# Mixer normalisation: shifts added by PE in PSUM and written by channel by ScalarE

**Trace summary.** The page is one execution under the profiler, slowest core; times in us unless marked ns, Lnnn a source line. Parts: engine busy times, 40 slices in busy tenths (PEclk is TensorE's granted clock), DMA queues, the critical chain, the costliest instruction groups (busy, mean ns, idle before and its releaser), DMA issues. The chain is left out here.

```text
span 2090.0 us, 31211 instructions
## 1 busy us (share of the span) xinstructions
PE 1741.2 (83%) x11293; PEld 1329.0 (64%) x11293; DVE 1389.6 (66%) x3309; ACT 876.3 (42%) x1573; POOL 831.9 (40%) x870
## 2 busy tenths in 40 slices
PE   7878999799979996884347999999999730997998
PEld 4456776577757775663236877777887500885776
DVE  4556896688767886772887787878531157457774
ACT  1222443244324441441645564646576343115553
POOL 1210454225522453255001545454588566004544
PEclk8868998799989997995568999999999965998999
DMA  4000011101111111022422657566667460541111
GB/s 144 20 23 20 22 62 35 61 11 53 53 40 34 33 43 33 23 65 75 124 39 59 173 148 181 147 172 154 181 173 183 90 193 22 162 142 36 42 50 61
DMA packets 237636, 176.68 MB, mean 85 GB/s; under 512 B 81212, under 2 KB 231716, under 8 KB 237356
## 3 DMA queue, kind: packets, MB, share of 16 engines
q1 hardware_dynamic: 208968, 145.00, 23.6%
q0 software_dynamic: 18432, 27.54, 6.2%
q10 hardware_dynamic: 10084, 2.15, 0.5%
HBM read 133.39 MB, written 41.26 MB: 84 GB/s over the span
## 5 line engine op out<-in xcount | busy, mean ns | idle before, releaser
L1403 PE MATMUL ps<-late,w 128*128 128x256 f32 x1536 | 360.4, 385 | 2.9 <-ACT late L1571 2.9
L1403 PEld LDWEIGHTS ps<-late,w 128*128 128x128 f32 x1536 | 285.1, 192 | 39.5 <-ACT late L1571 5.3
L1298 POOL DMA_INDIRECT acc<-late,token_index x96 | 166.7, 1736 | 232.5 <-DVE late L1738 206.9
L579 POOL TENSOR_TENSOR numerators<-numerators,eps_kv_sum 128x272 f32<-128x272 f32 x64 | 48.7, 761 | 416.2 <-DVE numerators L1011 415.6
L1571 ACT ACTIVATE late<-ps,b_columns 128x256 f32<-128x256 f32 x384 | 158.7, 471 | 123.5 <-PE ps L1403 122.9
L1289 POOL DMA_INDIRECT gathered<-hrow,token_index x96 | 100.7, 1049 | 123.1 <-DMA token_index<-idx_dram 94.5
L949 DVE TENSOR_REDUCE key_max<-ps 128x8 f32<-128x512 f32 x128 | 82.3, 684 | 92.8 <-PE ps L700 92.6
L1738 DVE TENSOR_SCALAR late<-ps,gathered,inverse_sums 128x256 f32<-128x256 f32 x96 | 47.7, 538 | 133.0 <-PE ps L1427 128.4
L766 PEld LDWEIGHTS ps<-kv_blocks,query_featuresT 128*128 128x128 f32 x1024 | 122.9, 197 | 1.2 <-issue 1.0
L766 PE MATMUL ps<-kv_blocks,query_featuresT 128*128 128x34 f32 x1024 | 123.3, 277 | 0.0
L861 ACT ACTIVATE query_featuresT<-ps 128x512 f32<-128x512 f32 x128 | 75.4, 589 | 79.1 <-PE ps L756 79.1
(11 more groups left out here) (333 smaller groups left out, 4203.0 us busy)
## 6 DMA issues: line engine op xcount, KB each, us to landing
w<-in_L_ffn_W_dram SPq DMA_DIRECT2D x48, 1024.0 KB, 6.2
toeplitz_reversed<-kernel_dram SPq DMA_DIRECT2D x32, 512.0 KB, 3.9
w<-in_L_ffn_W_dram SPq DMA_DIRECT2D x48, 256.0 KB, 7.0
x_tiles<-in_L_attn_query_dram SPq DMA_DIRECT2D x16, 512.0 KB, 4.2
x_again<-in_L_attn_query_dram SPq DMA_DIRECT2D x16, 512.0 KB, 4.0
acc<-x_again SPq DMA_DIRECT2D x16, 512.0 KB, 2.9
hrow<-expert_in SPq DMA_DIRECT2D x16, 512.0 KB, 2.9
x_all<-acc SPq DMA_DIRECT2D x16, 512.0 KB, 8.3
```

Source lines behind the costliest of these rows:

```text
L1298: pool.indirect_dma_start(out=acc, out_offset=bass.IndirectOffsetOnAxis(idx[:, e // EG % 2, e % EG, t:t + 1], 0), in_=y[:, e % 3, t, :], i ...
L1403: m = pe.matmul(ps[HID[n % 3]][:, j % 2 * CAP:(j % 2 + 1) * CAP], w1[:, e % NW, j // 2 * KH + k, j % 2 * P:j % 2 * P + P], xgT[:, e % 2, k ...
```

**Starting point.**

- time, median of 3 runs: 2103.74 us (2103.74 to 2106.94)
- the profiled execution's own time: 2091.82 us
- its span: 2090.0 us
- busy, whole span: PE 83%, DVE 66%, ACT 42%, POOL 40%
- first normalisation by ScalarE: 1697.9 us
- last shift ends: 1771.4 us
- first matmul of the convolution: 1772.75 us
- one unit in steady state (products at 1731.05, 1740.83, 1750.60 us): 9.78 us
- busy per 10 us, 1720 to 1750 us: DVE 8.6, ACT 4.0 to 4.6, POOL 8.9 to 9.0, PE 0
- granted PE clock, 1700 to 1770 us: 0.50

**Task.**

```python
h = _layernorm(x) * (1 + ca) + sa            # the part the change rewrites
x = x + ga * _L1_attn_ref(h, A_log, B, C, D) # causal convolution per channel

def _layernorm(x, axis=-1, eps=1e-05):
    m = jnp.mean(x, axis=axis, keepdims=True)
    v = jnp.var(x, axis=axis, keepdims=True)
    return (x - m) / jnp.sqrt(v + eps)
```

**Patch.** VectorE now multiplies every group by its row of scales; Pool keeps gates, powers and shifts of the rows of statistics. PE copies each scaled group to PSUM with a matmul by the identity and adds the row of shifts with a second matmul, of a row of ones with the row of shifts; a group takes two banks. ScalarE copies the sum from PSUM to h3 by channel, two groups behind its normalisation. The banks of the taps move from 6 and 7 to 4 and 5, and the buffers `at` come free by PE's sum.

```diff
-            TAPS = (6, 7)
+            SUMS = ((0, 1), (6, 7))
+            TAPS = (4, 5)
...
             def pool_norm():
...
-                    if u >= 1:
-                        pool.wait_ge(normal, 2 * u)
-                        pool.wait_ge(ld_scale[(2 * u - 1) // BG], 32)
-                        xn = at[:, (2 * u - 1) % NA]
-                        pool.tensor_tensor(xn, xn, view(ca_row[:, (2 * u - 1) // BG, :], [0, G], [1, D]), ALU.mult).then_inc(half_scaled, 1)
+            def pe_norm():
+                for g in range(NG):
+                    pe.wait_ge(scaled, g + 1)
+                    pe.wait_ge(ld_scale[g // BG], 32)
+                    if g >= 2:
+                        pe.wait_ge(h3_part, g - 1)
+                    for half in range(2):
+                        bank = ps[SUMS[g % 2][half]]
+                        pe.matmul(bank[:, :], c.ident[:, :], at[:, g % NA, 2 * half:2 * half + 2, :].rearrange("p t d -> p (t d)"), start=True, stop=False)
+                        m = pe.matmul(bank[:, :], c.ones[0:1, :], view(sa_row[0:1, g // BG, :], [0, 2], [1, D]), start=False, stop=True)
+                    m.then_inc(summed, 1)
 
             def act_norm():
+                def keep(g):
+                    if g == 0:
+                        act.wait_ge(st_taps, 16)
+                    act.wait_ge(summed, g + 1)
+                    for half in range(2):
+                        m = act.activation(view(h3[:, :, :], [1, 2], [NT, D], at=g * G + 2 * half),
+                                           ps[SUMS[g % 2][half]][:, :].rearrange("p (t d) -> p t d", t=2), ACT.Copy)
+                    m.then_inc(h3_part, 1)
+
                 for g in range(NG):
...
-                        act.activation(ps[ROWS + b][:, 0:D], ca_row[:, b, :], ACT.Copy)
-                        act.activation(ps[ROWS + b][:, D:2 * D], sa_row[:, b, :], ACT.Copy).then_inc(rows_kept, 1)
+                        act.activation(ps[ROWS + b][:, 0:D], ca_row[:, b, :], ACT.Copy).then_inc(rows_kept, 1)
                     act.wait_ge(shifts, u + 1)
                     if g >= NA:
-                        act.wait_ge(h3_part, g - NA + 1)
+                        act.wait_ge(summed, g - NA + 1)
...
                     m.then_inc(normal, 1)
-                act.wait_ge(h3_done, 1)
+                    if g >= 2:
+                        keep(g - 2)
+                for g in range(NG - 2, NG):
+                    keep(g)
 
             def dve_norm():
...
-                def shift(g):
-                    if g == 0:
-                        dve.wait_ge(st_taps, 16)
-                    m = dve.tensor_tensor(view(h3[:, :, :], [1, G], [NT, D], at=g * G), at[:, g % NA], bank_row(g // BG, 1), ALU.add)
-                    m.then_inc(h3_part if g < NG - 1 else h3_done, 1)
...
                     if u:
-                        g = 2 * u - 2
-                        xn = at[:, g % NA]
-                        dve.wait_ge(rows_kept, g // BG + 1)
-                        dve.wait_ge(normal, g + 1)
-                        chain(dve.tensor_tensor(xn, xn, bank_row(g // BG, 0), ALU.mult))
-                        shift(g)
-                        dve.wait_ge(half_scaled, u)
-                        shift(2 * u - 1)
+                        for g in (2 * u - 2, 2 * u - 1):
+                            xn = at[:, g % NA]
+                            dve.wait_ge(rows_kept, g // BG + 1)
+                            dve.wait_ge(normal, g + 1)
+                            dve.tensor_tensor(xn, xn, bank_row(g // BG), ALU.mult).then_inc(scaled, 1)
```

More of the change, by code:

```diff
@@ L1865, in mixer @@
         ld_gate, ld_scale, ld_acc, ld_taps = sems("ld_mix_gate", B), sems("ld_mix_scale", B), sems("ld_mix_acc", NG), sems("ld_taps", NR)
-        gated, aggr, rows_kept, shifts, normal, half_scaled, h3_part = (
-            sem(n) for n in ("gated", "mix_aggr", "mix_rows_kept", "mix_shifts", "mix_normal", "half_scaled", "h3_part"))
-        h3_done, cleared = sem("h3_done"), sem("banks_cleared")
+        gated, aggr, rows_kept, shifts, normal, scaled, summed = (
+            sem(n) for n in ("gated", "mix_aggr", "mix_rows_kept", "mix_shifts", "mix_normal", "mix_scaled", "mix_summed"))
+        h3_part, cleared = sem("h3_part"), sem("banks_cleared")
         taps_summed, taps_copied, st_taps = sem("taps_summed"), sem("taps_copied"), sem("st_taps")
@@ L1885, in mixer, with bank_row @@
             ROWS = 2
-            TAPS = (6, 7)
-            def bank_row(b, kind):
-                return view(ps[ROWS + b][:, kind * D:kind * D + D], [0, G], [1, D])
+            SUMS = ((0, 1), (6, 7))
+            TAPS = (4, 5)
+            def bank_row(b):
+                return view(ps[ROWS + b][:, 0:D], [0, G], [1, D])
             def sp_norm():
@@ L1900, in sp_norm @@
                         sp.dma_start(sa_row[:, b, :], everyone(mod1[b, SA, :])).then_inc(ld_scale[b], 16)
-                sp.wait_ge(h3_done, 1)
+                sp.wait_ge(h3_part, NG)
             def pe_taps():
@@ L1924, in pool_norm @@
                 pool.wait_ge(c.pool_step.sem, c.pool_step.up())
-                for u in range(-1, NU + 1):
+                for u in range(-1, NU):
                     for g in (2 * u + 2, 2 * u + 3):
@@ L1936, in pool_norm @@
                         pool.tensor_tensor(rs[:, u % 2, 2, :], rs[:, u % 2, 2, :], rs[:, u % 2, 1, :], ALU.mult).then_inc(shifts, 1)
-                    if u >= 1:
-                        pool.wait_ge(normal, 2 * u)
-                        pool.wait_ge(ld_scale[(2 * u - 1) // BG], 32)
-                        xn = at[:, (2 * u - 1) % NA]
-                        pool.tensor_tensor(xn, xn, view(ca_row[:, (2 * u - 1) // BG, :], [0, G], [1, D]), ALU.mult).then_inc(half_scaled, 1)
-                pool.wait_ge(h3_done, 1)
-            def act_norm():
+                pool.wait_ge(h3_part, NG)
+            def pe_norm():
[9 more added lines that the diff above has]
+                    m.then_inc(summed, 1)
+            def act_norm():
+                def keep(g):
[6 more added lines that the diff above has]
+                    m.then_inc(h3_part, 1)
                 for g in range(NG):
@@ L2001, in mixer @@
             act_taps()
+            pe_norm()
             act_norm()
@@ L2028, in pe_program @@
         def pe_program():
-            pe.wait_ge(h3_done, 1)
+            pe.wait_ge(h3_part, NG)
             pe.wait_ge(cleared, 1)
@@ L2084, in dve_program @@
             step = c.dve_step
-            dve.wait_ge(h3_done, 1)
+            dve.wait_ge(h3_part, NG)
             for bank in (0, 1):
```

**Forecast.** ScalarE was to pace the normalisation at 64 to 69 us against 73.6 us; startup waits of 4 to 5 us and 2 us of gaps, less 2 us from a warm convolution, left 0 to 6 us gained: 2100.5 us, range 2092 to 2109.

**Effect.** The kernel now needs 2.9% more time.

The changed kernel takes 2163.22 us (median of 4 runs, 2161.36 to 2163.83), the kernel before 2103.74 us (median of 4 runs, one more than in the table above, 2098.50 to 2106.94): ratio 1.0289, 95% interval 1.0265 to 1.0313, 59.5 us slower.

The account below looks back on a forecast made before the run.

Parts of the forecast that it names:

- eight per unit make 6.9 us at full clock, so PE nearly fits: PE in the normalisation: four 512-column fp32 matmuls per group, about 0.86 us streaming each, 6.9 us per eight-tile unit.
- The way to slower that was named: PE in the normalisation: gaps between groups keep its clock at 0.5, about 2125 us; slower by over 0.2% had 0.18.
- the forecast's 13.7 us: PE in the normalisation: time of a unit's eight matmuls if the clock stays at 0.5, against 9.78 us a unit before.
- VectorE lost its shifts and ceased to pace: VectorE in the normalisation: loses 30.3 us of shifts, gains eight products of 1.22 us; unit falls to about 6.1 us.
- 0.95 to 1.1 us forecast from VectorE's rows: ScalarE's 512-column eviction to h3 by channel: 0.59 us contiguous, plus VectorE's strided-write surcharge of 0.7 ns per element.
- ScalarE would also have been the pacing engine: Normalisation: ScalarE, with 4.0 us of normalising and four evictions per unit, paces at 7.9 to 8.5 us a unit.
- 64 to 69 us of work: ScalarE's normalising and evictions in all, against 73.6 us from its first normalisation to the last shift before.
- 4 to 5 us of startup waits and 2 us of gaps: Normalisation: losses expected to eat most of the gain from ScalarE's pacing; PE's cold start costs some 4 us.
- The 2 us forecast for a convolution that starts with PE at full clock: Convolution after the normalisation: PE enters it warm, worth some 2 us.
- the 0 to 6 us that it gave: Whole kernel: summed gain of the change, 3 us likeliest; faster by over 0.2% had 0.40.

**Why the prediction was wrong.**

The forecast was 2100.5 us, a small gain; 2163.22 us was measured, 59.5 us above the kernel before.

**The main cause: one-row matmuls held PE's clock at half for the whole stage.** The change adds the row of shifts with a matmul that uses 1 of 128 rows. With it in every second place, PE (TensorE) was busy 10.00 of every 10 us at a granted clock of 0.50 (1.2 GHz), one 512-column fp32 matmul took 2.0 us, and the 64 of them took 128 us. The stage, from the first matmul of the taps to the first of the convolution, grew from 96.2 to 156.2 us. With the same sum formed by all 128 rows of the identity and the shift (128 rows of ones gave much the same stage, 88.2 us), the clock rose to 1.00, a matmul took 0.86 us, ScalarE's wait for PE fell from 71.4 to 3.6 us, and the stage took 87.8 us instead of 156.2. That kernel ran in 2092.76 us against 2099.64 us for the kernel before on the same chip, ratio 0.9961 (0.9932 to 0.9991). So the restructuring gains 8.4 us of its stage (96.2 to 87.8, one trace each), and the one row loses 68.4 us.

**The step that failed** was "eight per unit make 6.9 us at full clock, so PE nearly fits" (eight matmuls for a unit of eight tiles, four for a group). It took the full clock for granted to an engine that is kept busy. The row behind it was a matmul of the taps, which has 128 rows, and whose clock rose some 4 us after PE's start. The figure is right for such matmuls: with 128 rows on both sides a group took 3.4 us. It didn't carry over to the one-row shape, of which the trace of before held none. The Trainium skill, in TensorE: Matmul & The Clock Gate, Part 1, says that a hardware block sets the clock by how busy PE has been recently and that sustained activity releases it. If busy is read as the profile's busy share, this trace should show full clock; it shows 0.50 at a share of 1.00 for nearly 130 us, and the measurement decides: busy in the trace isn't enough.

The trace of the kernel before already held such a stretch, with no one-row matmul in it (window, length, busy time of PE, PE's weight loads, VectorE, ScalarE and Pool, granted clock, DMA share, GB/s):

```profile
110.00:120.00 10.00, 9.92 (x44) 7.85 (x43) 2.62 (x5) 2.80 (x5) 1.89 (x1) 0.50 0.08 18
```

PE worked there on matmuls of 128 rows with only 8 columns, of 64 rows with 256 columns and of 128 rows with 128 columns. It had started at 106.9 us after 6.7 us of idle time and was counted as busy 9.92 of the 10 us, with the clock at half. So one-row matmuls are not the only ones that go with it.

**The way to slower that was named** had the right place and the wrong reason. It said that gaps between groups would keep the clock at 0.5 and give about 2125 us. There were no gaps in the changed kernel. With the shift left out PE did have gaps, and the clock was 0.83, 1.00, 0.97 and 0.69 in the four stretches of 10 us from 1720 to 1760 us: it fell at times and rose again. The sum was wrong too: 13.7 us a unit of eight tiles against 9.78 us makes 31 us over eight units, about 2135 us and not 2125. And 16.0 us a unit was measured. A matmul with all 128 rows took 1.7 us at the low clock, which gives the forecast's 13.7 us; the mixture with one-row matmuls took 2.0 us.

**The start wasn't it either.** With PE kept busy up to the first group the one-row stream ran at full clock for 19 us, then fell to half without any idle time of PE before; that kernel still took 2155.08 us.

**What was right.** VectorE lost its shifts and ceased to pace. ScalarE's write by channel costs more than a contiguous one: 1.05 us in the changed kernel, within the 0.95 to 1.1 us forecast from VectorE's rows, against 0.59 us. The Trainium skill, in SBUF — State Buffer, Specifications (TRN2), says that an access which crosses to a new 16-byte line pays a penalty; channels here lie 256 bytes apart, and this agrees with it. ScalarE would also have been the pacing engine, as forecast: with the full-row shift it was busy 10.00 of 10 us, and took 65.4 us from its first normalisation (1705.3 us) to the end of its last eviction (1770.7 us), where 64 to 69 us of work were forecast. The forecast 4 to 5 us of startup waits and 2 us of gaps on top were too many: its wait for PE was only 3.6 us in all. The 2 us forecast for a convolution that starts with PE at full clock don't show: its first 128 instructions took 7.2 us in the kernel before and 7.5 us with the full-row shift. The kernel that the forecast had in mind thus gained 6.9 us by the medians, a little more than the 0 to 6 us that it gave.

**What stays open** is what it is in one-row matmuls that lowers the clock. Using all rows changed two things at once: the rows at work, and the pace. Where rows of 1 and 128 alternate, a matmul starts every 1.05 us at full clock and every 2.0 us at half; where all have 128, every 0.86 and 1.7 us. So the mixture has pauses of 0.2 to 0.3 us a matmul (my estimate, the differences of these figures) that the busy share doesn't show. Whether the clock follows the idle rows or these pauses, no run separates. Against pauses alone speaks that with the shift left out PE stood idle for 5.2 of the 10 us from 1730 to 1740 us, at a clock of 1.00.

Open is also how few rows are too few. The convolution of the kernel before alternates matmuls of 128 rows with matmuls of 16 rows, sixteen instructions of each in turn, and its clock is 1.00 (a row of PE's timeline, and a stretch):

```profile
1780.92 1.09 PE L2054 MATMUL ps<-outof,states 16*64 16x128 f32 x16
1780.00:1800.00 20.00, 20.00 (x306) 16.83 (x308) 9.45 (x11) 3.58 (x6) 0.00 (x0) 1.00 0.51 150
```

Sizes between 1 and 16 weren't tried, nor was a stream with fewer one-row matmuls.

**What to carry to other kernels.**

A rank-one matmul (a row of ones times a row of biases) isn't a cheap matmul: it takes as much time as a full one of as many columns (2.07 us against 2.08 us here), and where such matmuls are half of PE's work the whole engine can run at half clock. If the row lies on all partitions anyway, add it with the identity and all rows. The full-row form gained 6.9 us where the one-row form lost 59.5 us. Before PE's free time is counted as capacity at full clock, look for a stretch with matmuls of the same shape, rows included, and read the granted clock there beside the busy time.

**What the runs showed that was not expected.**

The clock can be at 0.50 with PE busy 10.00 of 10 us, and can fall from 1.00 to 0.50 in the midst of uninterrupted work: with PE kept busy up to the first group it fell at about 1740 us, 19 us after one-row matmuls had begun to alternate with full ones.

Even at full clock the mixture costs more: a matmul started every 1.05 us where one-row and 128-row ones alternate, and every 0.86 us where all have 128 rows. Over 64 matmuls that would be 12 us of PE's time, an estimate.
